# Selective scan block with adaptive LayerNorm and gated FFN: gate sign folded into the input, carries copied by DMA, consumers later in the plan, rows of C spread in plain fp32

## What was changed

- The sign of the first gate goes into the modulation (h times the sign), W and the projection of B and C are multiplied by the sign once, and the gate's size goes into delta, with A divided by it. One modulated copy of the input (hmod, now two buffers) serves all that hmod and hmodg served; hmodg is gone.
- The shift of the second modulation becomes a bias made from the weights (wb), up's scale goes into down_sb, and of the second modulated input there are only two rounded parts: the first from ScalarE, the second from VectorE (K lo0, lo1) straight out of PSUM. The fp32 copy h2 and GpSimd's subtraction are gone.
- The 48 carries of the scan go from the state to `last` by a DMA from SyncE, not by ScalarE.
- C is no longer held in two rounded parts: its rows are spread from bc_sb, fp32, over 32 partitions.
- In the plan most consumers stand one or two slots later, the transposes that add a product come 3 slots after it and last in a slot, the drives are made 3 slots ahead (4 before), with 12 buffers (10 before); SyncE's loads of rows of B stand one slot earlier.
- In the setup VectorE has more small operations ahead of W.

The diff, cut to its core:

```diff
 PLAN = {
     "vector": [
-        (16, "K hdn4"), (1.5, "K x2"), (2, "K st0"), (2.5, "K st1"), (18.5, "K out0"), (3, "K agg"), (20, "K out1"),
-        (6.5, "F clo"), (8.5, "F delta0"), (8.5, "F delta1"), (-4, "F st0"), (-3.5, "F st1"), (-3.5, "F agg"),
-        (13, "K hdn5"), (13.5, "K hdn0"), (14, "K hdn1"), (14.5, "K hdn2"), (15.5, "K hdn3"),
+        (17.5, "K hdn4"), (1.5, "K x2"), (2, "K st0"), (2.5, "K st1"), (2.5, "K agg"), (19, "K out0"), (21, "K out1"),
+        (7.5, "K lo0"), (8, "K lo1"), (9.5, "F delta0"), (10.5, "F delta1"),
+        (-4, "F st0"), (-3.5, "F st1"), (-3.5, "F agg"),
+        (14.5, "K hdn5"), (15, "K hdn1"), (15.5, "K hdn0"), (16.5, "K hdn2"), (17, "K hdn3"),
     ],
     "gpsimd": [
-        (3, "K rstd"), (4, "F cap"), (7, "K lo"), (9, "F u"), (-3, "F rstd"),
+        (4, "K rstd"), (6, "F cap"), (11, "F u"), (-2, "F rstd"),
     ],
     "scalar": [
-        (-2, "F xn0"), (-1.5, "F xn1"), (0.5, "F hmod0"), (1, "F hmod1"), (1.5, "F hmodg0"), (2, "F hmodg1"),
-        (2.5, "F exp0"), (3, "F zb0"), (3, "F exp1"), (3.5, "F zb1"), (4, "K xn0"), (4.5, "K xn1"),
-        (5.5, "K h2hi0"), (6, "F bc"), (6, "F chi"), (6.5, "K h2_0"), (7, "K h2hi1"), (7.5, "K h2_1"),
-        (7.5, "F ln0"), (8, "F ln1"), (9, "K gate0"), (9.5, "K gate1"), (10, "K gate2"), (10.5, "K gate3"),
-        (11, "K gate4"), (11.5, "K mixed"), (12, "K silu"),
+        (-0.5, "F xn0"), (0, "F xn1"), (2.5, "F hmod0"), (3, "F hmod1"), (4.5, "F exp0"), (4.5, "F zb0"),
+        (5, "F exp1"), (5, "F zb1"), (5.5, "K xn0"), (6, "K xn1"), (7, "K hi0"), (7.5, "K hi1"), (8, "F bc"),
+        (8.5, "F ln0"), (10, "K gate0"), (10.5, "F ln1"), (10.5, "K gate1"), (11.5, "K gate2"),
+        (12, "K gate3"), (12.5, "K mixed"), (13, "K gate4"), (13.5, "K silu"),
     ],
     "tensor": [
-        (0, "F xT"), (2, "F z"), (5, "K h2T"), (5, "F bc"), (7, "F sp"), (8, "K gate0"), (9, "K gate1"),
-        (9, "K gate2"), (10, "K gate3"), (10, "K gate4"), (10, "K mixed"), (11, "K up1"), (12, "K up0"),
-        (14, "K up2"), (14, "K up3"), (15, "K up4"), (17, "K down0"), (17, "K down1"), (19, "K down2"),
-        (19, "K down3"),
+        (1, "F xT"), (18, "K down0"), (18, "K down1"), (3, "F z"), (20, "K down2"), (20, "K down3"), (6, "K h2T"),
+        (6, "F bc"), (7, "F sp"), (9, "K gate0"), (9, "K gate1"), (10, "K gate2"), (11, "K gate3"), (11, "K mixed"),
+        (12, "K gate4"), (13, "K up0"), (14, "K up1"), (15, "K up2"), (16, "K up3"), (16, "K up4"),
     ],
     "sync": [
-        (18, "K out0"), (20, "K out1"), (7, "F bc"),
-        (-6, "B 0"), (-4, "B 1"), (-2, "B 2"), (0, "B 3"), (2, "B 4"), (4, "B 5"), (6, "B 6"), (8, "B 7"),
-        (-3, "C 0"), (1, "C 1"), (5, "C 2"), (9, "C 3"),
+        (19, "K out0"), (21, "K out1"), (6, "F bc"),
+        (-7, "B 0"), (-5, "B 1"), (-3, "B 2"), (-1, "B 3"), (1, "B 4"), (3, "B 5"), (5, "B 6"), (7, "B 7"),
+        (-4, "C 0"), (0, "C 1"), (4, "C 2"), (8, "C 3"),
...
-LEAD = 4
-ADD_LAG = 2
+LEAD = 3
+ADD_LAG = 3
 KEEP_LAG = 1
 WARM_UP = 24
 KEEP_WARM = 5
-RING_DRV = 10
+RING_DRV = 12
 RING_STATE = 4
 GROUP = 2
...
 def add_slot(n):
 
-    return 3 if n == 0 else N if n >= N - 2 else n + ADD_LAG
+    return min(n + ADD_LAG, N)
...
             sp.dma_start(dtproj_sb[:, :], dtprojT).then_inc(proj_loaded, 16)
+            def keep_last(c, n):
+
+                sp.wait_ge(scan_done, upto_scan(c, n, HALVES - 1))
+                sp.dma_start(last[:, n, :], state[(c * N + n) % RING_STATE][:, :, CHUNK[c] - 1],
+                             allow_slow_non_contiguous=True).then_inc(upto_kept(c, n)[0], 16)
+
             for step in steps:
                 for slot in range(N):
+                    if 0 <= step < NCH - 1:
+                        keep_last(step, slot)
                     for kind, name, c in side_tasks("sync", step, slot):
...
-                elif name == "lo":
-                    pool.wait_ge(*emptied(("K h2T", c, HALVES - 1)))
-                    nc.gpsimd.tensor_tensor(h2_lo[:, :, 0:S], h2[:, :, 0:S], h2_hi[:, :, 0:S].bitcast(F32),
-                                            ALU.subtract).then_inc(h2_lo_ready, 1)
...
+                    for task in side_tasks("gpsimd", step, slot):
+                        side_work(*task)
                     if step >= 0:
                         for c, n in lagged(step, slot, -LEAD):
                             drive(c, n)
                     for c, n in lagged(step, slot, KEEP_LAG):
                         if n in POOL_C:
                             times_c(c, n)
-                    for task in side_tasks("gpsimd", step, slot):
-                        side_work(*task)
...
                 elif name in ("hmod0", "hmod1"):
 
                     h = int(name[4:])
-                    act.wait_ge(mod_steps, 1)
-                    src, i, k = side_bank(("F xT", c, h))
-                    act.wait_ge(side_full[i], k + 1)
-                    nc.scalar.activation(hmod[:, h, 0:S], src[:, 0:S], ACT.Identity,
-                                         scale=mod[:, 2 + h:3 + h], bias=mod[:, h:h + 1]).then_inc(hmod_ready, 1)
-                elif name in ("hmodg0", "hmodg1"):
-
-                    h = int(name[5:])
                     act.wait_ge(mod_steps, 2)
                     if c > 1:
 
                         act.wait_ge(u_ready, c - 1)
                         act.wait_ge(dterm_done, c - 1)
                     src, i, k = side_bank(("F xT", c, h))
-                    nc.scalar.activation(hmodg[:, c % 2, h, 0:S], src[:, 0:S], ACT.Identity,
+                    act.wait_ge(side_full[i], k + 1)
+                    nc.scalar.activation(hmod[:, c % 2, h, 0:S], src[:, 0:S], ACT.Identity,
                                          scale=gmod[:, HALVES + h:HALVES + h + 1], bias=gmod[:, h:h + 1])\
                       .then_inc(side_free[i], 1)
...
+                elif kind == "K" and name[:2] == "hi":
+
+                    h, at = int(name[-1]), 6
                     act.wait_ge(*emptied(("S mod2", 0, 0)))
                     src, i, k = side_bank(("K h2T", c, h))
                     act.wait_ge(side_full[i], k + 1)
-                    done = h2_hi_ready if to is h2_hi else side_free[i]
-                    nc.scalar.activation(to[:, h, 0:S], src[:, 0:S], ACT.Identity, scale=mod[:, at + 2 + h:at + 3 + h],
-                                         bias=mod[:, at + h:at + h + 1]).then_inc(done, 1)
+                    nc.scalar.activation(h2_hi[:, h, 0:S], src[:, 0:S], ACT.Copy, scale=mod[:, at + 2 + h:at + 3 + h])\
+                      .then_inc(h2_hi_ready, 1)
...
                 elif name == "bc":
                     src, i, k = side_bank(("F bc", c, 0))
-                    if c:
-                        act.wait_ge(bc_stored, 16 * c)
+                    if c > 1:
+                        act.wait_ge(bc_stored, 16 * (c - 1))
+                        act.wait_ge(row_ready, (c - 1) * len(DVE_C))
                     act.wait_ge(side_full[i], k + 1)
-                    nc.scalar.activation(bc_sb[:, 0:S], src[0:2 * N, 0:S], ACT.Copy).then_inc(bc_ready, 1)
-                elif name == "chi":
-
-                    src, i, k = side_bank(("F bc", c, 0))
-                    if c > 1:
-
-                        act.wait_ge(row_ready, (c - 1) * len(DVE_C))
-                    nc.scalar.activation(c_parts[0:2 * N, c % 2, 0:S], src[0:2 * N, 0:S], ACT.Copy).then_inc(chi_ready, 1)
+                    nc.scalar.activation(bc_sb[:, c % 2, 0:S], src[0:2 * N, 0:S], ACT.Copy).then_inc(side_free[i], 1)
...
                     nc.scalar.preload_act_table_set("natural_log_exp_and_others")
 
-            def keep_last(c, n):
-
-                act.wait_ge(scan_done, upto_scan(c, n, HALVES - 1))
...
+            nc.vector.tensor_copy(sel[:, :], ident[0:2 * N, N:2 * N]).then_inc(sel_ready, 1)
...
-                elif name == "clo":
-
-                    src, i, k = side_bank(("F bc", c, 0))
-                    dve.wait_ge(chi_ready, c + 1)
-                    nc.vector.tensor_tensor(c_parts[2 * N:4 * N, c % 2, 0:S], src[0:2 * N, 0:S],
-                                            c_parts[0:2 * N, c % 2, 0:S].bitcast(F32), ALU.subtract)\
-                      .then_inc(side_free[i], 1)
...
-                    nc.vector.tensor_tensor(delta[:, c % 2, h, 0:S], delta[:, c % 2, h, 0:S], src[:, 0:S],
-                                            ALU.max).then_inc(side_free[i], 1)
+                    nc.vector.scalar_tensor_tensor(delta[:, c % 2, h, 0:S], src[:, 0:S], gabs[:, h:h + 1],
+                                                   delta[:, c % 2, h, 0:S], ALU.mult, ALU.max)\
+                      .then_inc(side_free[i], 1)
+                elif name in ("lo0", "lo1"):
+
+                    h = int(name[2:])
+                    dve.wait_ge(h2_hi_ready, HALVES * c + h + 1)
+                    src, i, k = side_bank(("K h2T", c, h))
+                    nc.vector.scalar_tensor_tensor(h2_lo[:, h, 0:S], src[:, 0:S], mod[:, 8 + h:9 + h],
```

(127 more changed lines are left out.)

81 lines of the change are left out of this document (43 added, 38 removed), and 15 rows, old and new, of tables (FIRST, PLACE).

## What the kernel has to compute

```python
def step(h, inp):                       # _selective_ssm, over L = 2048
    x_t, dt_t, B_t, C_t = inp
    dA = jnp.exp(dt_t[..., None] * A[None])
    dBx = dt_t[..., None] * B_t[:, None, :] * x_t[..., None]
    h = dA * h + dBx
    y_t = jnp.einsum('bdn,bn->bd', h, C_t) + D_param * x_t
    return (h, y_t)
# delta = softplus(dt @ dt_proj_w.T + dt_proj_b), A = -exp(A_log)

mod = (_silu(L0_c) @ L0_wmod).reshape(L0_c.shape[0], 6, 1, -1)
sa, ca, ga, sb, cb, gb = (mod[:, 0], mod[:, 1], mod[:, 2], mod[:, 3], mod[:, 4], mod[:, 5])
ga = (2 * (ga >= 0) - 1) * jnp.maximum(jnp.abs(ga), 0.25)
gb = (2 * (gb >= 0) - 1) * jnp.maximum(jnp.abs(gb), 0.25)
h = _layernorm(x, axis=-1) * (1 + ca) + sa
x = x + ga * _L0_attn_ref(h, ...)       # the scan
h = _layernorm(x, axis=-1) * (1 + cb) + sb
x = x + gb * _L0_ffn_ref(h, ...)        # (silu(h @ gate.T * gate_s) * (h @ up.T * up_s)) @ down.T * down_s
```

## Where the time went without the edit

| | |
|---|---|
| time, median of 3 runs | 392.27 us (392.23 to 397.02) |
| profiled execution: time, span | 390.5 us, 388.6 us |
| busy, share of the span | PE 68%, DVE 67%, POOL 66%, ACT 48% |
| mean granted TensorE clock | 0.794 |
| chain that ended last | POOL 29%, PE 26%, issue 14%, DVE 13%, ACT 11%, DMA 3% |

### One profiled run, no edit

How to read it: one execution, slowest core, us unless ns; L and a number is a source line. 1 busy time by engine, 2 the same in 40 slices (tenths; PEclk the granted TensorE clock), 3 DMA queues, 4 the chain that set the end, 5 groups by cost and what they waited for, 6 DMA issues and landing times.

```text
span 388.6 us, 3720 instructions
## 1 busy us (share of the span) xinstructions
PE 265.9 (68%) x1190; PEld 196.3 (51%) x1190; DVE 258.9 (67%) x340; ACT 185.4 (48%) x318; POOL 257.1 (66%) x146
## 2 busy tenths in 40 slices
PE   8910947744576658737799369475993693775996
PEld 8600834333453536526567156263772472554774
DVE  3136499899269868789595965598969445970221
ACT  2546425743436585973454826832247168205320
POOL 2038799999984899999158699983586972213000
PEclk9975587855568887888699768867996679598999
DMA  8359971143544141341022965230139200000001
GB/s 294 117 117 307 166 167 69 41 111 113 97 104 93 31 93 63 117 100 42 0 48 72 148 147 110 71 90 1 44 80 173 58 2 0 0 0 29 27 0 57
DMA packets 20117, 33.03 MB, mean 85 GB/s; under 512 B 1856, under 2 KB 7168, under 8 KB 20096
## 3 DMA queue, kind: packets, MB, share of 16 engines
q1 hardware_dynamic: 19680, 31.95, 34.5%
q10 hardware_dynamic: 416, 0.81, 0.6%
HBM read 30.40 MB, written 2.36 MB: 84 GB/s over the span
## 4 chain that ended last, share of the span: by engine, by line
POOL 29%; PE 26%; issue 14%; DVE 13%; ACT 11%; DMA 3%; SPq 2%; DVEq 0%; POOLq 0%; ACTq 0%
POOL drv L546 16%; POOL drv L559 7%; PE side L1055 6%; DVE state L861 6%; PE sums L1133 5%; DVE drv L842 4%; ACT decay L719 3%; DMA brow<-bc_dram 3%; PE side L1088 3%; PE side L1010 2%; ACT gates L701 2%; POOL h_lo L506 2%; PE rows_ps L1107 1%; PE decay L1072 1%; PE side L1072 1%
## 5 line engine op out<-in xcount | busy, mean ns | idle before, releaser
L546 POOL TENSOR_TENSOR drv<-u,brow 128x1024 f32<-128x1024 f32 x64 | 153.4, 2411 | 12.9 <-DMA brow<-bc_dram 12.7
L861 DVE TENSOR_TENSOR_SCAN state<-decay,last,drv 128x512 f32<-128x512 f32 x96 | 121.3, 1274 | 44.9 <-ACT decay L719 44.8
L1133 PE MATMUL sums<-ident,drv 128*128 128x128 f32 x512 | 89.1, 332 | 54.7 <-POOL drv L559 46.2
L719 ACT ACTIVATE decay<-delta,A 128x512 f32<-128x512 f32 x128 | 87.5, 685 | 70.4 <-DVE state L861 68.0
L1133 PEld LDWEIGHTS sums<-ident,drv 128*128 128x128 f32 x512 | 72.3, 171 | 73.2 <-POOL drv L559 52.8
L559 POOL TENSOR_TENSOR drv<-state,crow 128x1024 f32<-128x1024 f32 x28 | 66.1, 2360 | 33.3 <-DVE state L861 33.2
L1107 PE MATMUL rows_ps<-c_parts,sel 64*128 64x512 f32 x36 | 22.7, 631 | 58.2 <-DVE drv L842 54.2
L842 DVE TENSOR_TENSOR drv<-state,rows_ps 128x512 f32<-128x512 f32 x72 | 47.6, 662 | 1.6 <-PE rows_ps L1107 1.6
L861 DVE TENSOR_TENSOR_SCAN state<-decay,drv 128x512 f32<-128x512 f32 x32 | 38.5, 1214 | 14.4 <-ACT decay L719 9.2
L1107 PEld LDWEIGHTS rows_ps<-c_parts,sel 64*128 64x128 f32 x36 | 8.3, 229 | 71.6 <-DVE drv L842 61.5
L1088 PE MATMUL side<-down_sb,gates 128*128 128x256 f32 x120 | 31.6, 414 | 2.5 <-ACT h L637 2.5
(11 more groups left out here) (127 smaller groups left out, 321.5 us busy)
## 6 DMA issues: line engine op xcount, KB each, us to landing
brow<-bc_dram SPq DMA_DIRECT2D x32, 512.0 KB, 5.6
crow<-bc_dram SPq DMA_DIRECT2D x12, 512.0 KB, 7.9
resid<-in_x SPq DMA_DIRECT2D x4, 512.0 KB, 6.6
out<-resid SPq DMA_DIRECT2D x8, 256.0 KB, 2.1
crow<-bc_dram SPq DMA_DIRECT2D x4, 256.0 KB, 8.8
gates<-in_wmod ACTq DMA_DIRECT2D x1, 768.0 KB, 5.8
gates<-in_wmod SPq DMA_DIRECT2D x1, 768.0 KB, 7.1
ffn_sb<-in_gateT SPq DMA_DIRECT2D x1, 640.0 KB, 6.7
```

Source lines behind the costliest of these rows:

```text
L546: nc.gpsimd.tensor_tensor(drv[j % RING_DRV][:, :, 0:S], u[:, c % 2, :, 0:S], b.unsqueeze(1).to_broadcast([P, HALVES, S]), ALU.mult).then_i ...
L719: nc.scalar.activation(decay[i % RING_DECAY][:, 0:S], delta[:, c % 2, h, 0:S], ACT.Exp, scale=A[:, h * N + n:h * N + n + 1]).then_inc(deca ...
L861: nc.vector.tensor_tensor_scan(state[j % RING_STATE][:, h, 0:S], decay[i % RING_DECAY][:, 0:S], drv[j % RING_DRV][:, h, 0:S], before, ALU. ...
L1133: ins = nc.tensor.matmul(sums[:, b * D + h * P:b * D + (h + 1) * P], of[:, h, b * P:(b + 1) * P], ident[:, :], is_transpose=True, start=Fa ...
```

## On the chip

New time over old: 0.934, so faster.

| | before | changed |
|---|---|---|
| time, median | 392.37 us (392.23 to 397.02, 4 runs) | 371.13 us (365.85 to 374.26, 4 runs) |
| profiled execution: time, span | 390.5, 388.6 us | 369.53, 367.7 us |
| scans: first starts, last starts | 32.8, 339.8 us | 33.9, 308.1 us |
| from the last scan's start to the end | 48.8 us | 59.6 us |
| chain that ended last | POOL 29%, PE 26%, DVE 13% | PE 52%, DVE 28%, POOL 1% |

The ratio is 0.934 (95% interval 0.920 to 0.949). In the profiled executions the scans' stretch became 32.8 us shorter, the scans start 1.1 us later, and 10.8 us are given back behind them.

What follows compares the result with a forecast made beforehand. Handovers between in-order lists set the time, no engine being full and GpSimd nearest to it. Savings of 18 us less 10 us of costs give 8 us, about 384 us; predicted 384.5 us, range 373 to 398.

Steps and rivals of the forecast that it cites:

- looser distances: At chunk starts: 12 drive buffers, later adds and earlier loads of B close part of GpSimd's gaps, credited 4 us.
- ScalarE's 23 us and GpSimd's subtraction: Over the chunks: removed ScalarE passes, 23 us, credited a quarter, 6 us; GpSimd's second part of h2, about 6 us.
- the fp32 spreads cost 8 us: On TensorE, later slots of a chunk: 36 spreads cost 29 us more, of which a quarter to a third is charged.
- the longer setup costs 2 us: Before W: the longer setup adds 2 us.
- the tail saves 2 us: In the tail: a shorter way from h to its parts saves 2 us.
- The strongest way to the other side: Spreads delay FFN products and adds, carries land late for scans: about 403 us; chance 0.12 of slower by over 2%.

## Looking back

### Why the prediction was wrong

The direction was right, the size was not: 8 us were forecast (384.5 us, range 373 to 398), 21 came (371.13 us, the median of four runs; the mean of its two shorter ones is 367.7, 26 us less than before).

**Main cause.** The kernel got faster because its in-order engines stopped asking so often for results that were not there yet. With all the old work kept and only the order changed (side tasks one or two slots later, with the PSUM banks that go with them; TensorE's transposes of products 3 slots behind the product and last in the slot; drives 3 slots ahead) the kernel took 362.2 us against 392.7: 30 us. With only the transposes moved it took 374.9 us, with only the places moved 374.6 (370.3 over its two shorter runs). The engine that showed the loss was VectorE, whose scans stood 53.9 us for decays. The causes were further up: TensorE 54.5 us before products, ScalarE 28.7 us before gates, 16.9 before hmod and 13.4 before the softplus input; where the timeline was looked at, TensorE's adds stood ahead of the transposes of xn, and a decay whose input was ready stood behind hmod in ScalarE's list. With the order alone changed, TensorE's wait for products fell from 54.5 to 10.9 us and VectorE's for decays from 53.9 to 28.0. By the medians the changed kernel's 21 us are these 30, about 1 net of the removed work, and 10 given back to the plain fp32 spreads of C (with them as fp32r it took 361.2 us against 371.1). By the means without each kernel's longest runs the same sum is 32, nothing for the removed work, and 6.5 given back: 26.

One thing goes along with the waits and was not held fixed, TensorE's clock. With the order alone changed its mean granted clock was 0.820 for 0.794 before, and its 1190 matmuls took 256.9 us instead of 265.9. With only the places moved the matmuls took 265.7 us (granted clock 0.824), as before, and the kernel was 18 to 22 us faster all the same; for the rest of the gain it stays open how much goes through the clock.

**The step that failed: looser distances (more drive buffers, later adds, earlier loads of B) should close part of the gaps that GpSimd shows at chunk starts, credited with 4 us.** The prediction saw that no engine was full and that handovers set the time, and then priced the handovers last and least. It read them on GpSimd, the engine nearest to full. It did not take the lists of waits: 53.9 us of VectorE on decays and 54.5 us of TensorE on products stood there. It gave the later places of the consumers no term of their own. The term was 30 us or more, not 4, and none of that needs the two extra drive buffers: the kernel that gained 30 us had the old 10.

**The step that ScalarE's 23 us and GpSimd's subtraction are worth 12 us.** In the whole they were worth about 1 us: with new order and fp32r spreads, the kernel with the removed work back took 362.2 us and the one without it 361.2, ranges overlapping. This is not because the work lay off the path. From the first scan's start to the last's the kernel without it was 8.6 us shorter (265.5 for 274.1 us), VectorE's waits for decays fell from 28.0 to 14.6 us, and GpSimd's share of the chain that ended last from 32% to 18%. But its first scan starts 2.5 us later and its tail is 5.2 us longer. The two kernels differ in the carries by DMA, in the setup and in two drive buffers as well, and what each of these gives or costs was not taken apart; nor does any run show what the removed work is worth in the old order without the fp32 spreads.

**The step that the fp32 spreads cost 8 us.** Right in kind and in size: put back to fp32r, the changed kernel took 361.2 us, 9.9 less by the medians, 8.4 less between the profiled executions and 6.5 less over the shorter runs. They add 24 us of busy TensorE (290.6 against 266.6), of which between a quarter and two fifths reached the end. The Trainium skill (FP8 and Floating Point Precision, TensorE Precision Notes) says that true fp32 makes four passes through the array. No run here has a spread in a single pass to set beside it; against the fp32r spread of the kernel before, the trace shows two recorded matmuls for one and 49.5 us of busy time for 22.7, a factor of 2.2.

**The step that the longer setup costs 2 us.** The first scan starts at 33.9 us, 1.1 us later than before. In the new order the new setup costs 2.5 us (31.4 us with the old one). In the old order it costs nothing that shows (32.6 us against 32.8), where two kernels with the old setup and the old places differ by 0.8 us (32.8 and 33.6).

**The step that the tail saves 2 us.** It lost 10.8: from the last scan's start to the end 59.6 us for 48.8. The chain of the changed kernel at this place:

```profile
313.95 2.17 PE side L1076 x8
316.12 2.63 PE sums L1153 x24
...
323.17 4.60 PE side L1108 x10
...
328.61 2.36 PE side L1108 x10
...
335.05 4.06 PE side L1108 x10
339.74 2.35 PE side L1108 x10
```

This is the other side of "later": with no next chunk, work that was put off stands bare. The last three products are added in one run (24 transposes at 316.12), behind two up products, and all four down products of the chunk before (L1108) lie on the chain, two of them ahead of the transposes of xn_K; before, two of the four ran while VectorE and GpSimd were still at the LayerNorm. Old work with the new order took 54.7 us for the same stretch, and new work with the old order 49.3. So the order alone costs 5.9 us here, the new work alone 0.5, and the two together 4.4 more than that. With the adds put back to 2 slots behind and first in the slot (and 10 drive buffers), the changed kernel took 54.1 us: about half of the loss hangs on the adds. The saving of 2 us shows in neither order.

**The strongest way to the other side** did not come: the carries as scattered DMAs landed in 1.9 us at the median, and VectorE's list of waits shows none for them. The way over the handovers was real, though: with the smaller work, the plain fp32 spreads and the carries by DMA in the old order, GpSimd stood 49.8 us in all for rows of B, and the kernel took 416.3 us, 24 more than before.

**Where the time is now.** With 32.8 us less of scans, GpSimd is nearly full in the first and second chunk. Windows of the changed kernel: stretch, busy us of PE, PEld, DVE, ACT and POOL (instructions), granted clock, DMA share, GB/s:

```profile
34.00:102.00 68.00, 50.57 (x214) 34.31 (x214) 59.78 (x70) 35.48 (x55) 63.97 (x33) 0.70 0.60 137
102.00:166.00 64.00, 51.47 (x223) 33.49 (x224) 55.13 (x71) 42.24 (x63) 63.25 (x36) 0.82 0.43 97
166.00:242.00 76.00, 63.50 (x287) 42.51 (x287) 63.73 (x77) 43.19 (x63) 65.01 (x33) 0.88 0.48 88
```

GpSimd is busy for 63.97 of 68 us in the first chunk and for 63.25 of 64 us in the second. The chain that ended last holds only 1% of GpSimd, however, so that it sets the pace there is not shown. In the third no engine is full: GpSimd, VectorE and TensorE are busy for 84 to 86% of the stretch each, which leaves the handovers.

### What to carry to other kernels

Where in-order engines hand to each other and none is full, the first question is who asks too early, ahead of how much work goes. Read the list of waits of every engine, follow the largest one up until an engine stands before an unready input with ready work behind it, and price a change of order by those waits. Moving consumers a slot or two later shortened the steady part here (307.0 to 274.1 us with the same work) and lengthened the tail (48.8 to 54.7 us). Work taken away is to be priced by stage as well: 8.6 us gained in the scans were nearly all lost ahead of them and behind them.

### What the runs showed of the hardware

The 48 carries of 128x2 elements raised the DMA packets from 20,117 to 33,174, 13,057 more, where 48 x 256 elements are 12,288; the remaining 769 were not traced. That fits the Trainium skill (DMA: Bandwidth & Descriptors, Rules for kernel authors), which says that a non-contiguous last dimension becomes one descriptor per element. Each carry still landed in 1.9 us (median; 12.1 at the most), and the bytes moved hardly changed (33.03 and 33.10 MB). The busy time of ScalarE that they replace was 9.2 us.

Each of the two recorded matmuls of a plain fp32 spread took from 587 to 1218 ns with the same shape, an fp32r one from 490 to 793; over the first chunk's scans, where the granted clock averaged 0.70, the median was 1054 ns, and over the whole kernel 691.
